# Transfers of 125 rows split into 120 and 5 partitions, and a power over row deviations taken in five parts

## The edit

Each load and store of 125 rows in the two phases becomes two transfers, one of partitions 0 to 119 and one of partitions 120 to 124. Both add to the same semaphore, whose waits count 32 in place of 16. The power is taken for groups 0, 1, 2-3, 4-7 and 8-19 in turn, each part with its own product on VectorE, and ScalarE waits for a part when it comes to the part's first group.

```diff
+LT, LT_MOST, BOTH = 125, 120, 32
+def two_parts(eng, out, in_, sem):
+    eng.dma_start(out[0:LT_MOST], in_[0:LT_MOST]).then_inc(sem, 16)
+    eng.dma_start(out[LT_MOST:LT], in_[LT_MOST:LT]).then_inc(sem, 16)

 # last output phase
-    eng.dma_start(skip_at(g, t), group(skip, g)[:, t, :].rearrange("p (a c) -> p a c", a=2)).then_inc(sk[g % 2], 16)
+    two_parts(eng, skip_at(g, t), group(skip, g)[:, t, :].rearrange("p (a c) -> p a c", a=2), sk[g % 2])
-    eng.dma_start(group(table, g), y[0:LT, g % 2]).then_inc(st[g % 2], 16)
+    two_parts(eng, group(table, g), y[0:LT, g % 2], st[g % 2])

 # quantized phase
+firsts = [0, 1, 2, 4, 8]
+parts = [slice(a * QT, b * QT) for a, b in zip(firsts, firsts[1:] + [QGROUPS])]
-    eng.dma_start(x[g % R][:, :, :], group(rows_in, g)).then_inc(ld[g % R], 16)
+    two_parts(eng, x[g % R][:, :, :], group(rows_in, g), ld[g % R])
-    eng.dma_start(group(out, g), yo[g % S][:, :, :]).then_inc(st[g % S], 16)
+    two_parts(eng, group(out, g), yo[g % S][:, :, :], st[g % S])
-    eng.tensor_tensor(rs[:, :], vr[:, :], half[:, :], ALU.pow).then_inc(s["rstd"], 1)
+    for part_ in parts:
+        eng.tensor_tensor(rs[:, part_], vr[:, part_], half[:, part_], ALU.pow).then_inc(s["rstd"], 1)
-    eng.wait_ge(s["rstd"], 1)
-    eng.scalar_tensor_tensor(nb[:, :], sm[:, :], -0.5, rs[:, :], ALU.mult, ALU.mult).then_inc(s["nb"], 1)
-    static_pipeline([(2, round_rows), (1, largest), ...
+    def shift(g):
+        if g < len(parts):
+            eng.wait_ge(s["rstd"], g + 1)
+            eng.scalar_tensor_tensor(nb[:, parts[g]], sm[:, parts[g]], -0.5, rs[:, parts[g]], ALU.mult, ALU.mult).then_inc(s["nb"], 1)
+    static_pipeline([(0, shift), (2, round_rows), (1, largest), ...
 # ScalarE, norm(g)
+    if g in firsts:
+        eng.wait_ge(s["nb"], firsts.index(g) + 1)
-    eng.wait_ge(s["nb"], 1)
```

More of the change, by code:

```diff
@@ L25 @@
 MAGIC = 1.5 * 2.0 ** 23
-LT = 125
+LT, LT_MOST, BOTH = 125, 120, 32
 LGROUP = TILES * LT
@@ L2056, in load_skip @@
                     for t in range(TILES):
-                        eng.dma_start(skip_at(g, t), group(skip, g)[:, t, :].rearrange("p (a c) -> p a c", a=2)).then_inc(sk[g % 2], 16)
+                        two_parts(eng, skip_at(g, t), group(skip, g)[:, t, :].rearrange("p (a c) -> p a c", a=2), sk[g % 2])
                 def store(g):
                     eng.wait_ge(s["y"], (g + 1) * TILES)
-                    eng.dma_start(group(table, g), y[0:LT, g % 2]).then_inc(st[g % 2], 16)
+                    two_parts(eng, group(table, g), y[0:LT, g % 2], st[g % 2])
                 static_pipeline([(0, load_skip), (2, store)], LGROUPS)
                 for q in range(2):
-                    eng.wait_ge(st[q], 16 * (LGROUPS // 2))
+                    eng.wait_ge(st[q], BOTH * (LGROUPS // 2))
             @block.gpsimd
@@ L2093, in add @@
                     eng.wait_ge(s["M"], g + 1)
-                    wait(eng, st[q], g // 2 * 16)
+                    wait(eng, st[q], g // 2 * BOTH)
                     for t in range(TILES):
                         eng.tensor_tensor(y[0:LT, q, t, :], O[g % 4][0:LT, t, :], b2t[0:LT, :], ALU.add).then_inc(s["add"], 1)
-                    eng.wait_ge(sk[q], (g // 2 + 1) * 16 * TILES)
+                    eng.wait_ge(sk[q], (g // 2 + 1) * BOTH * TILES)
                     for t in range(TILES):
@@ L2230, in load @@
                     wait(eng, s["y"], (g - R + 1) * QT)
-                    eng.dma_start(x[g % R][:, :, :], group(rows_in, g)).then_inc(ld[g % R], 16)
+                    two_parts(eng, x[g % R][:, :, :], group(rows_in, g), ld[g % R])
                 def store(g):
                     eng.wait_ge(s["y"], (g + 1) * QT)
-                    eng.dma_start(group(out, g), yo[g % S][:, :, :]).then_inc(st[g % S], 16)
+                    two_parts(eng, group(out, g), yo[g % S][:, :, :], st[g % S])
                 static_pipeline([(0, load), (5, store)], QGROUPS)
                 for q in range(S):
-                    eng.wait_ge(st[q], 16 * len(range(q, QGROUPS, S)))
+                    eng.wait_ge(st[q], BOTH * len(range(q, QGROUPS, S)))
             @block.gpsimd
@@ L2305, in step @@
                         if t == 0:
-                            wait(eng, st[g % S], g // S * 16)
+                            wait(eng, st[g % S], g // S * BOTH)
                             eng.wait_ge(s["k1"], g + 1)
@@ L2321, in _ @@
                 eng.scalar_tensor_tensor(vr[:, :], dev[:, :], 1.0 / D, va[:, :], ALU.mult, ALU.add).then_inc(s["vr"], 1)
-                eng.wait_ge(s["rstd"], 1)
-                eng.scalar_tensor_tensor(nb[:, :], sm[:, :], -0.5, rs[:, :], ALU.mult, ALU.mult).then_inc(s["nb"], 1)
-                static_pipeline([(2, round_rows), (1, largest), (3, hidden_round), (1, unit), (3, hidden_clamp), (1, levels),
+                def shift(g):
+                    if g < len(parts):
+                        eng.wait_ge(s["rstd"], g + 1)
+                        eng.scalar_tensor_tensor(nb[:, parts[g]], sm[:, parts[g]], -0.5, rs[:, parts[g]], ALU.mult, ALU.mult).then_inc(s["nb"], 1)
+                static_pipeline([(0, shift), (2, round_rows), (1, largest), (3, hidden_round), (1, unit), (3, hidden_clamp), (1, levels),
                                  (3, hidden_largest), (1, up_scale), (3, hidden_unit), (4, final(0)), (3, hidden_levels), (4, final(1)),
@@ L2331, in norm @@
                     q = g % 2
-                    eng.wait_ge(ld[g % R], (g // R + 1) * 16)
+                    if g in firsts:
+                        eng.wait_ge(s["nb"], firsts.index(g) + 1)
+                    eng.wait_ge(ld[g % R], (g // R + 1) * BOTH)
                     wait(eng, s["rnd"], g - 1)
```

## The program it belongs to

```python
# last of 4 layers of the second graph network, then the outer skip
h = relu((h - mu) * rsqrt(var + BN_EPS) * gamma + beta)
x = relu(h @ W2 + b2)
x3 = x2 + x

# the fourth network: layer norm of each row, then two products on 8-bit levels
u = (x3 - mean(x3)) / sqrt(var(x3) + 1e-05)
h = bitlinear(u, w_up)        # 512 -> 64, row scale 127 / max|u|, ternary weights
h = clip(round(relu(h)), -128, 127)
out = x3 + bitlinear(h, w_down)   # 64 -> 512
```

## Where the time went without the edit

| what | us |
|---|---|
| median of 3 runs | 5455.0 |
| lowest and highest run | 5451.49, 5458.86 |
| the profiled execution, its own time | 5455.23 |
| its span in the trace | 5453.5 |
| PE busy | 4359.9 (80%) |
| DVE busy | 2961.8 (54%) |
| ACT busy | 1973.3 (36%) |
| last output phase, first to last final sum (line 2101) | 4773.7 to 5103.9 |
| quantized phase, first load issued to end of span | 5123.2 to 5453.5 |

### Its profile

The page is one execution under the profiler, slowest core; times in us unless marked ns, Lnnn a source line. Parts: engine busy times, 40 slices in busy tenths (PEclk is TensorE's granted clock), DMA queues, the critical chain, the costliest instruction groups (busy, mean ns, idle before and its releaser), DMA issues. The chain is left out here.

```text
span 5453.5 us, 66903 instructions
## 1 busy us (share of the span) xinstructions
PE 4359.9 (80%) x22753; PEld 3491.7 (64%) x22753; DVE 2961.8 (54%) x6261; ACT 1973.3 (36%) x3360; POOL 1238.6 (23%) x1184
## 2 busy tenths in 40 slices
PE   5766979899898738833898979898898979877454
PEld 2334868678786626621797839885797839855333
DVE  3435754377686665547554445544554455555554
ACT  0111213222235413301335733375335743333343
POOL 1322112211340017744330033202330033200000
PEclk9887989999998856655899959998799959999655
DMA  8995237622798626769552265324552275433333
GB/s 237 298 272 154 77 108 239 234 96 76 289 404 303 230 53 123 129 161 318 177 162 78 92 229 163 113 92 173 184 163 82 92 232 161 120 115 122 112 127 123
DMA packets 498203, 915.19 MB, mean 168 GB/s; under 512 B 103243, under 2 KB 124303, under 8 KB 497149
## 3 DMA queue, kind: packets, MB, share of 16 engines
q1 hardware_dynamic: 328319, 573.42, 31.8%
q0 software_dynamic: 110592, 227.24, 15.8%
q10 hardware_dynamic: 59026, 111.10, 5.4%
HBM read 587.90 MB, written 322.46 MB: 167 GB/s over the span
## 5 line engine op out<-in xcount | busy, mean ns | idle before, releaser
L690 PE MATMUL hidden_O<-hidden_xh,layer_hi 128*128 128x256 f32 (+1 forms) x2560 | 729.9, 285 | 0.0
L691 PE MATMUL hidden_O<-hidden_xh,layer_lo 128*128 128x256 f32 (+1 forms) x2560 | 718.0, 280 | 0.0
L692 PE MATMUL hidden_O<-hidden_xl,layer_hi 128*128 128x256 f32 (+1 forms) x2560 | 717.7, 280 | 0.0
L690 PE MATMUL output_O<-layer_hi,output_hh 128*128 128x512 f32 (+1 forms) x1268 | 520.3, 410 | 128.6 <-DVE output_hl L2089 86.1
L691 PE MATMUL output_O<-layer_hi,output_hl 128*128 128x512 f32 (+1 forms) x1268 | 515.2, 406 | 0.0
L692 PE MATMUL output_O<-layer_lo,output_hh 128*128 128x512 f32 (+1 forms) x1268 | 514.0, 405 | 0.0
L1855 POOL DMA_INDIRECT hidden_agg<-edge_sums,edge_where x316 | 338.6, 1072 | 758.3 <-DVE hidden_xin L1902 607.6
L1886 ACT ACTIVATE hT<-hidden_O,hidden_b 128x256 f32<-128x256 f32 (+1 forms) x640 | 247.5, 469 | 660.4 <-PE hidden_O L692 660.4
L691 PEld LDWEIGHTS hidden_O<-hidden_xh,layer_lo 128*128 128x128 f32 x2560 | 486.3, 190 | 0.0
L690 PEld LDWEIGHTS hidden_O<-hidden_xh,layer_hi 128*128 128x128 f32 x2560 | 485.6, 190 | 0.6 <-DVE hidden_xl L1063 0.4
L692 PEld LDWEIGHTS hidden_O<-hidden_xl,layer_hi 128*128 128x128 f32 x2560 | 484.5, 189 | 0.0
(11 more groups left out here) (387 smaller groups left out, 9879.2 us busy)
## 6 DMA issues: line engine op xcount, KB each, us to landing
hidden_xin<-g SPq DMA_DIRECT2D x156, 512.0 KB
order_basis<-in_L_gnn_basis SPq DMA_DIRECT2D x128, 480.0 KB, 16.1
g<-output_y SPq DMA_DIRECT2D x117, 512.0 KB, 2.7
edge_sums<-message_res SPq DMA_DIRECT2D x160, 256.0 KB
edge_sums<-relation_res SPq DMA_DIRECT2D x80, 256.0 KB, 2.0
x<-output_y SPq DMA_DIRECT2D x40, 500.0 KB
quant_x<-x SPq DMA_DIRECT2D x20, 1000.0 KB
out<-quant_yo SPq DMA_DIRECT2D x20, 1000.0 KB
```

The lines of the kernel that those rows point to most:

```text
L690: eng.matmul(out, a_hi, b_hi, start=start, stop=False)
L691: eng.matmul(out, a_lo, b_hi, start=False, stop=False)
L692: return eng.matmul(out, a_hi, b_lo, start=False, stop=stop)
```

## Forecast, written ahead of the run

The prediction took both phases as waiting for transfers on five of sixteen DMA engines. Savings of 76 us (output groups), 8 us (passage) and 95 us (quantized phase) make 179 us off 5455, so 5276 us, range 5238 to 5320.

## On the chip

Faster: a run takes 3.2% less time than it did.

| what | before | after |
|---|---|---|
| median, us (4 runs each) | 5453.24 | 5279.06 |
| ratio | | 0.9682, 95% interval 0.9665 to 0.9698 |
| span of the profiled execution, us | 5453.5 | 5279.7 |
| last output phase, group 1 to group 39, first to last final sum | 324.7 | 238.4 |
| from there to the first load of the quantized phase | 19.3 | 16.3 |

The three stretches save 86.3 + 3.0 + 87.6 = 176.9 us. The part ahead of them, which the change does not touch, happened to be 3.1 us longer in this execution (the sums begin at 4782.3 in place of 4779.2 us), and 176.9 - 3.1 is the 173.8 us between the spans. A group of the last output phase takes (238.4 - 0.7) / 38 = 6.3 us, by the same sum 8.5 us before.

The account below looks back on a forecast made before the run.

Parts of the forecast that it names:

- The dealing of partitions: Both touched phases: 125 partitions go to five engines, 25 each; 120 to fifteen, eight each; the fullest then carries nine rows.
- The way that was named to a slower time: Both phases: 120 partitions also go to five engines, doubled issues add some 20 us, 5475 us; chance of slower 0.02.
- Transfers should take about 0.36 of their time.: Both phases: with nine rows in place of 25 on the fullest engine, transfers take about 0.36 of their time.
- Last output phase, 6.4 us a group: Last output phase: 6.4 us a group in place of 8.3, the sum still waiting for the store of two groups earlier.
- 76 us were set for the groups: Last output phase: 40 groups save 1.9 us each, 76 us.
- 8 us for the passage to the next phase: End of the last output phase: its last store and the start of the next loads give about 8 us more.
- 8.3 us a group: Last output phase before the change: 24 matmuls a group, 145 in 50 us, so 8.3 us a group.
- Quantized phase, 235 us: Quantized phase: 6 us to the first norm, 192 to the last, 37 behind it: 235 us in place of 330, 95 saved.
- 10.4 us apart: Quantized phase before the change: where data was there, two norms stood 10.4 us apart.
- 10.1 us a round: Quantized phase: 19 rounds of 10.1 us, 192 us from the first norm to the last.
- The power in five parts: Start of the quantized phase: the 13.1 us power would hold the first norm, but its first part is a twentieth.

## Afterwards

### Why the prediction came out

The main cause of the gain is that 125 partitions ran on five of the sixteen DMA engines, and 120 run on fifteen. Before, the DMA engines were busy 0.33 of the time in both phases at 122 and 125 GB/s, no more than with loads alone; VectorE waited 84.7 of 200 us in the last output phase for a store, and in the quantized phase ScalarE's norm waited 12 times in 220 us for a load, 5.2 us each. Split into 120 and 5, the first loads of the quantized phase fill the engines (0.99) and move 204 GB/s, and both phases go over to another limit: 324.7 us became 238.4 us in the last output phase, 330.3 us became 242.7 us in the quantized one. The proof is the split into 124 and 1 partitions: still two transfers, but 124 has no divisor up to sixteen above four, and the kernel took 5611.57 us, 3% more than with whole transfers (5446.94 us on that chip), both phases 1.25 times as long, at a share of 0.26. With one phase split at a time, that phase saved about 90 us and the other nothing.

By the Trainium skill, "DMA: Bandwidth & Descriptors", section "Why a DMA increments its semaphore by 16 and not by 1", a transfer runs on the largest number of engines up to sixteen that divides the slowest dimension (of those that are not one) of both sides, here the partitions. The shares of this case agree: 0.26, 0.33, 0.66 and 0.99 for 124, 125, 100 and 120 partitions, which is 4, 5, 10 and 15 sixteenths, each with some 5% on top.

**The dealing of partitions (125 to five engines, 120 to fifteen).** Held, as above. The way that was named to a slower time, 120 partitions on five engines too, did not occur; no run shows the 20 us that were set for its doubled issues.

**"Transfers should take about 0.36 of their time."** This step failed. With loads alone the rate went from 125 to 204 GB/s, so a transfer takes 125/204 = 0.61 of its time, not 9/25. Five engines moved 25 GB/s each, fifteen 14 GB/s each, and with 100 and 25 partitions ten moved 17 GB/s each. Why each engine was slower with more of them was not found; transfers of the front phase reach 303 GB/s before the change and 299 after it. The miss cost the forecast little, since at 0.61 the transfers of a quantized group would need an estimated 16.1 x 0.61 = 9.8 us, still under the 10.8 us that a round takes by its computing. It shows in the first norm, which waits for its load and comes 8.0 us after the issue of that load in place of 6.

**Last output phase, 6.4 us a group by the store that is issued behind four loads.** The mechanism held, the size was 6.3. VectorE waited 47.1 us in 200 us for that store; with the store issued ahead of the loads the wait vanished, the phase took 211.0 us, and the kernel 5257.53 us. With 100 and 25 partitions the sum came 6.0 us (median) after the issue of the store that it waits for in place of 3.4 us, a group took 7.6 us, and the kernel 5333.49 us, although the DMA engines were busy only 0.44 of the time. The terms of the sum were missized: 76 us were set for the groups, where the measured 8.5 us a group before would have given 84 (the phase saved 86.3), and 8 us for the passage to the next phase, where 3.0 us came. The forecast took 8.3 us a group from one window of 50 us that held 145 matmuls; 100 us of the same phase held 278, which is 8.6 us a group.

**Quantized phase, 235 us.** It took 242.7 us. Two norms "10.4 us apart" was a misreading of the chain: the first of the two pieces began with the second norm of its group, because the first norm had just been held by a load, and the other piece began with the first norm of the next group. The chain of the kernel before shows where the first group really began, right behind the load:

```profile
5133.54 25.10 DMA quant_x<-x
5158.64 0.02 issue
5158.67 0.03 ACT quant_nr L2336
```

From 5158.7 to 5169.8 us the round was 11.1 us, and after the change rounds at the granted clock of 0.50 (1.2 GHz) measured 11.1 us. Over the sixteen rounds from the fourth group to the last they averaged 10.8 us, because in some of them the clock rose for a while (0.82 from 5145 to 5155 us) and the four down products took 1.3 us in place of 1.96. The forecast then set 10.1 us a round, less than even its misread 10.4 and without a row for it; only rounds with the raised clock were that short. That from the first to the last group came 193.8 us against 192 forecast was luck: the three rounds that fill the pipeline took 7.1 us each and made up for it. Behind the last group's first norm 40.9 us passed in place of 37. Before it had been 49.8 us, of which 16.4 lay behind VectorE's last result; after the change 7.5 lay there, so the shorter stores at the end gave 8.9 us back, not 12.

**The power in five parts.** It was expected to keep 13 us off the start. With the split transfers and the power whole, the first norm came 15.2 us after the first load in place of 8.0 us, and the power stood on the chain of waits; but the phase was longer by only 3.6 us and the time did not differ (ratio to the kernel before 0.9687 against 0.9682). It gains a few microseconds at most. With whole transfers in the quantized phase it gained nothing: the phase took 331.8 us with the power in parts and 330.3 us without.

The total came close (5276 us, range 5238 to 5320, against 5279.06 us) in part by luck, because errors offset: the output phase and the passage saved 89.3 us for 84, the quantized phase 87.6 us for 95.

### What to carry to other kernels

If a stage that waits for transfers shows a DMA share stuck near a small number of sixteenths, look at the partition count and its largest divisor up to sixteen: 125 gives five, 124 four, 120 fifteen, and a second transfer for the few rows left cost less than it brought. A split that lifts the throughput limit still leaves the latency of each transfer: look next at which store frees a buffer, and issue it ahead of loads that have time. When reading a period from a chain of waits, take the same instruction of both groups; a piece marked x3 of four may begin with the second.

### What the runs showed of the hardware

- With the same 1000 KB loads alone on the engines, the rate of one DMA engine fell with the number that ran: about 25 GB/s with four or five (99 and 125 GB/s), 17 with ten (174 GB/s), 14 with fifteen (204 GB/s). It is no general rule: the front phase has 303 GB/s with all sixteen busy, 19 each. The cause stays open.
- The issue of the small part is not cheap on SyncE: in the last output phase 0.76 us for five partitions against 0.88 us for 120, where the whole load of 125 took 0.76 us. So four skip loads take 3.4 us a group.
- With loads outstanding, the issue itself is held. With whole transfers the first two of the six first loads of the quantized phase were issued in 0.3 and 0.9 us, the other four held SyncE for 7.9 to 9.0 us each, 34.6 us in all; split into 120 and 5 all six took 18.0 us.
- A power over 4 columns takes 1.0 us, over 48 columns 8.0 us and over 80 columns 13.1 us, so splitting into five (4, 4, 8, 16 and 48 columns) added about 1.3 us in all (14.45 us of GpSimd).
